# Finding the neighbours of a sparse graph: five per row gathered to the row's own partition, the rest in one edge chunk per tile

## The edit

The search is made another way. TensorE multiplies each block of 256 columns of adj (its upper 16 bits read as bf16) by a diagonal of a power of two of the block's number and sums the 16 blocks, with the column number added, so that each of 256 values codes a block and a column; VectorE takes the eight largest, clears them, takes the eight next, and decodes four tiles at a time. The first five neighbours of a row (KD) are gathered straight to the row's own partition; those beyond five go to one edge chunk of 128 instead of five chunks. Their scores are taken against G directly, and their weights are written as diagonals. A tile has six gathers instead of five, in both layers. Empty places point at an added row of zeros in each table. G's products are made for 16 tiles in the preamble (EARLY) and for the other 16 in the first turns of the loop. The node softmax's reductions across partitions move from GpSimd to TensorE, the bias is added to X by GpSimd, h is kept in G until the product replaces it, LEAD goes from 4 to 5, and there are five gather slots instead of four.

```diff
-NQ = 4
-QC = N // NQ
-SEG_CAP = 8
-L = NQ * SEG_CAP
-CH = 5
-EDGES = CH * P
-LAST = N - 1
-SLOTS = 4
-LSLOTS = 8
-LEAD = 4
+
+BLK = 256
+NBLK = N // BLK
+KD = 5
+TOP = 16
+L = TOP + 4 + 2
+LO = L - KD
+LC = L + LO + 1
+NOWHERE = 1.0e15
+BATCH = 4
+NB = T // BATCH
+LB = 16
+CH = KD + 1
+SLOTS = 5
+RING = 6
+LEAD = 5
 ABUF = 3
 GRP = 8
 GROUPS = [(0, 8), (8, 16), (16, 24), (24, 30), (30, 32)]
 GW = D + 1
+EARLY = 16
+PER_I = 4
+ZTURN = 4
...
+        AH = A[:].bitcast(BF16).rearrange("p b (n two) -> p b n two", two=2)[:, :, :, 1]
...
+                sp.dma_start(t0_t[:, i * GRP:(i + 1) * GRP, :], G[:, i * GRP:(i + 1) * GRP, 0:D]).then_inc(stored0[i], 16)
...
+            def gather(t, table, sems):
+                for c in range(CH):
+                    g.indirect_dma_start(out=HJ[:, t % SLOTS, c, :], out_offset=None, in_=table,
+                                         in_offset=bass.IndirectOffsetOnAxis(ap=NBR[:, t, c:c + 1], axis=0)).then_inc(sems[t % SLOTS], 16)
+
             for t in range(T):
                 nbr.wait(g, t)
                 if t >= SLOTS:
                     zt_ps.wait(g, t - SLOTS)
-                for c in range(CH):
-                    g.indirect_dma_start(out=HJ[:, t % SLOTS, c, :], out_offset=None, in_=table0,
-                                         in_offset=bass.IndirectOffsetOnAxis(ap=NBR[:, t, c:c + 1], axis=0)).then_inc(gath[t % SLOTS], 16)
+                gather(t, table0, gath)
...
-            def find(t, q):
-
-                if q == 0:
-                    v.wait_ge(in_a[t % ABUF], 16 * (t // ABUF + 1))
-                    if t >= LSLOTS:
-                        node.wait(v, t - LSLOTS)
-                found.by(V.max_index(IDX[:, t % LSLOTS, q, :], ones8[:], A[:, t % ABUF, q, :]))
...
+            def top(t):
+                code.wait(v, t)
+                top8.by(V.max(W[:, t, 0:8], bC[t % 2][:, 0:BLK]))
+
+            def clear(t):
+                top8.wait(v, t)
+                cleared.by(V.match_replace(C2[:, t % 2, :], W[:, t, 0:8], bC[t % 2][:, 0:BLK], 0.0))
+
+            def rest(t):
+                cleared.wait(v, t)
+                found.by(V.max(W[:, t, 8:16], C2[:, t % 2, :]))
+
+            def decode(b):
+
+                ts = slice(b * BATCH, (b + 1) * BATCH)
+                ls = slice(b * BATCH % LB, b * BATCH % LB + BATCH)
+                step = lambda k: dec.wait(v, b, k)
+                WU = W[:, ts, :].bitcast(U32)
+                found.wait(v, ts.stop - 1)
+                dec.by(V.tensor_scalar(PT[:, :, 0:TOP], WU[:, :, 0:TOP], 0x7F800000, None, ALU.bitwise_and))
+                step(1)
+                dec.by(V.tensor_tensor(RES[:], W[:, ts, 0:TOP], PT[:, :, 0:TOP].bitcast(F32), ALU.subtract))
+                step(2)
+                for j in range(BATCH):
+                    dec.by(V.max(W[:, b * BATCH + j, TOP:TOP + 8], RES[:, j, :]))
+                step(6)
+                dec.by(V.tensor_scalar(PT[:, :, TOP:], WU[:, :, TOP:TOP + 2], 0x7F800000, None, ALU.bitwise_and))
+                step(7)
+                dec.by(V.tensor_tensor(W[:, ts, TOP + 4:L], W[:, ts, TOP:TOP + 2], PT[:, :, TOP:].bitcast(F32), ALU.subtract))
+                step(8)
+                dec.by(V.tensor_copy(WI[:], W[:, ts, 0:L]))
+                dec.by(V.tensor_scalar(EI[:], WU[:, :, 0:L], 15, 0xFF00, ALU.logical_shift_right, ALU.bitwise_and))
...
+                dec.by(V.scalar_tensor_tensor(LST[:, ls, 0:L], EI[:], -float(135 * BLK + N), WN[:], ALU.add, ALU.add))
+                dec.by(V.reduce_sum(DEG[:, ts], VAL[:, ts, :], AX.X))
+                step(14)
+                dec.by(V.tensor_tensor(DV[:], LST[:, ls, 0:KD], VAL[:, ts, 0:KD], ALU.mult))
+                for j in range(BATCH):
+                    t = b * BATCH + j
+                    ins = V.tensor_tensor_scan(CUM[:, t % LB, :], VAL[:, t, KD:L], VAL[:, t, KD:L], 0.0, ALU.add, ALU.bypass)
+                    if j == BATCH - 1:
+                        ins.then_inc(count.sem, 1)
+                step(16)
+                nbrd.by(V.tensor_scalar(NBR[:, ts, 0:KD], DV[:], float(N), float(N), ALU.add, ALU.min))
...
-                rmat.by(V.tensor_scalar(R[:, t % SLOTS, :], DIST[:], HALF[:, t:t + 1], None, ALU.is_le))
...
+                rmat.by(V.tensor_scalar(R[:, t % RING, :], DIST[:, t % 2, :], HALF[:, t:t + 1], None, ALU.is_le))
...
+            def direct_score(t, k):
+                n = CH * t + k
+                if k == 0:
+                    v.wait_ge(gath[t % SLOTS], 16 * CH * (t // SLOTS + 1))
+                    g_sb.wait(v, t)
+                if n >= 2:
+                    v.wait_ge(score.sem, n - 1)
+                score.by(V.tensor_tensor_reduce(out=prod[:, n % 2], in0=G[:, t, 0:D], in1=HJ[:, t % SLOTS, k, :], scale=1.0, scalar=0.0,
+                                                op0=ALU.mult, op1=ALU.add, accum_out=SD[:, t % RING, k:k + 1]))
+
+            def edge_score(t):
+                n = CH * t + KD
+                gexp.wait(v, t)
+                v.wait_ge(score.sem, n - 1)
+                score.by(V.tensor_tensor_reduce(out=prod[:, n % 2], in0=bG[:, 0:D], in1=HJ[:, t % SLOTS, KD, :], scale=1.0, scalar=0.0,
+                                                op0=ALU.mult, op1=ALU.add, accum_out=SO[:, t % 2:t % 2 + 1]))
+
+            def place_score(t):
                 score.wait(v, t)
-                scm.by(V.tensor_tensor(SM[:, s], MAT[:, s], sc[:, s, :].unsqueeze(2).broadcast_to([P, CH, L]), ALU.mult))
...
+            def diagonal(t, k):
+                if k == 0:
+                    expd.wait(v, t)
+                    if t >= 2:
+                        zt_ps.wait(v, t - 2)
+                diag.by(V.tensor_scalar(DG[:, t % 2, k, :], ident[:], EX[:, t % 2, k:k + 1], None, ALU.mult))
+
+            def edge_weight(t):
+                wt_ps.wait(v, t)
+                wedge.by(V.tensor_tensor_reduce(out=tl[:], in0=WT, in1=MAT[:, t % RING, :], scale=1.0, scalar=0.0,
+                                                op0=ALU.mult, op1=ALU.add, accum_out=WE[:, t % 2:t % 2 + 1]))
+
+            def weighted_matrix(t):
+                wedge.wait(v, t)
+                diag.by(V.tensor_scalar(DG[:, t % 2, KD, :], RT[:, t % RING, :], WE[:, t % 2:t % 2 + 1], None, ALU.mult))
+
...
-            def g_edges(t, j):
-                n = 3 * t + j
-                if n >= 3:
-                    v = n - 3
-                    pe.wait_ge(score.sem, 5 * (v // 3) + min(2 * (v % 3) + 2, CH))
-                for c in range(2 * j, min(2 * j + 2, CH)):
-                    mm = MM(bG[n % 3][:, (c % 2) * D:(c % 2 + 1) * D], R[:, t % SLOTS, c * P:(c + 1) * P], G[:, t, 0:D], start=True, stop=True)
-                gexp.by(mm)
...
+            def codes(t):
+                pe.wait_ge(in_a[t % ABUF], 16 * (t // ABUF + 1))
+                if t >= 2:
+                    cleared.wait(pe, t - 2)
+                MM(bC[t % 2][:, 0:BLK], ones_row[:], iota_row[:], start=True, stop=False)
+                for k in range(NBLK):
+                    mm = MM(bC[t % 2][:, 0:BLK], POW[:, k, :], AH[:, t % ABUF, k * BLK:(k + 1) * BLK], start=False, stop=k == NBLK - 1)
+                code.by(mm)
...
+            def g_edges(t):
+                g_sb.wait(pe, t)
                 if t >= 1:
+                    score.wait(pe, t - 1)
+                gexp.by(MM(bG[:, 0:D], R[:, t % RING, :], G[:, t, 0:D], start=True, stop=True))
...
+            for t in range(EARLY + 1):
+                if t < EARLY:
+                    turn0(t)
                 if t >= 1:
+                    product0(t - 1)
+                n = t * LEAD // EARLY
+                if t < EARLY and (t + 1) * LEAD // EARLY > n:
+                    codes(n)
+            codes(LEAD)
+            pe.wait_ge(in_w, 32)
+            for i in range(T + 6):
+                for t in late(i):
+                    turn0(t)
...
                 for d in range(KC):
-                    MM(b[:, d * P:(d + 1) * P], G[:, t, d * P:(d + 1) * P], ident[:], start=True, stop=False)
-                    for c in range(CH):
-                        mm = MM(b[:, d * P:(d + 1) * P], HJ[:, s, c, d * P:(d + 1) * P], RT[:, s, c, :], start=False, stop=c == CH - 1)
+                    ds = slice(d * P, (d + 1) * P)
+                    MM(bT[t % 2][:, ds], G[:, t, ds], ident[:], start=True, stop=False)
+                    for c in range(KD):
+                        MM(bT[t % 2][:, ds], HJ[:, s, c, ds], ident[:], start=False, stop=False)
+                    mm = MM(bT[t % 2][:, ds], HJ[:, s, KD, ds], RT[:, t % RING, :], start=False, stop=True)
                 y_ps.by(mm)
```

More of the change, by code:

```diff
@@ new lines, in edge_path @@
+        DIST = sb("DIST", [P, 2, P])
+        R = sb("R", [P, RING, P])
+        RT = sb("RT", [P, RING, P])
+        MAT = sb("MAT", [P, RING, LO])
+        tl = sb("tl", [P, LO])
+        js = sb("js", [P, 1])
+        prod = sb("prod", [P, 2, D])
+        SD = sb("SD", [P, RING, KD])
+        SO = sb("SO", [P, 2])
+        SM = sb("SM", [P, 2, LO])
```

(212 more changed lines are left out.)

527 lines of the change are left out of this document (207 added, 320 removed).

## What the kernel has to compute

```python
# x: 4096 x 256 float32; adj: 4096 x 4096, ones with probability 0.000976562 (about 4 in a row)
h = relu(layernorm(x))
e = (h @ edge_w) @ (h @ edge_w).T                  # 4096 x 4096
edge_att = softmax(where(adj > 0, e, -9e15), axis=1)
combined = softmax(h @ node_w, axis=0) * edge_att
x = x + (adj * combined) @ (h @ weight) + bias     # first layer
h = relu(layernorm(x))
A_ = adj + eye(4096)
d = rsqrt(A_.sum(axis=1))
x = x + relu(((A_ * d[:, None] * d[None, :]) @ h) @ W)   # second layer
```

## Where the time went without the edit

| | |
|---|---|
| time, median of 3 runs | 752.19 us (747.15 to 753.59) |
| the profiled execution's own time | 752.81 us |
| its span | 751.0 us |
| PE / DVE / ACT / POOL busy | 598.3 (80%) / 437.3 (58%) / 313.9 (42%) / 312.5 (42%) us |
| DMA | 127.32 MB, mean 170 GB/s |
| first gather of the first layer that the chain shows | 85.08 us |
| gathers of the second layer | first at 500.6 us, last at 726.4 us |
| chain that ended last | PE 61%, DVE 17%, issue 13%, POOL 3%, ACT 2%, DMA 2% |

### Its profile

How to read it: one execution, slowest core, us unless ns; L and a number is a source line. 1 busy time by engine, 2 the same in 40 slices (tenths; PEclk the granted TensorE clock), 3 DMA queues, 4 the chain that set the end, 5 groups by cost and what they waited for, 6 DMA issues and landing times.

```text
span 751.0 us, 10113 instructions
## 1 busy us (share of the span) xinstructions
PE 598.3 (80%) x3340; PEld 515.2 (69%) x3340; DVE 437.3 (58%) x1535; ACT 313.9 (42%) x660; POOL 312.5 (42%) x332
## 2 busy tenths in 40 slices
PE   2677558999999999999999999825648676677745
PEld 1555447888887888888888888715537565566635
DVE  2897879999988999898989575330101111111111
ACT  0688544665657575675565444430101110011101
POOL 0000333433424343333434435027677666676650
PEclk9999567988887988887979799977678588877868
DMA  8947976756656665567742232123343343443331
GB/s 288 368 169 231 371 246 202 278 195 250 243 198 222 221 240 202 197 245 235 260 158 64 69 94 72 56 85 105 97 113 106 107 112 99 124 115 109 108 92 35
DMA packets 50504, 127.32 MB, mean 170 GB/s; under 512 B 6673, under 2 KB 23826, under 8 KB 50450
## 3 DMA queue, kind: packets, MB, share of 16 engines
q1 hardware_dynamic: 35090, 84.68, 31.8%
q0 software_dynamic: 15360, 41.96, 19.1%
HBM read 114.03 MB, written 12.58 MB: 169 GB/s over the span
## 4 chain that ended last, share of the span: by engine, by line
PE 61%; DVE 17%; issue 13%; POOL 3%; ACT 2%; DMA 2%; another core or an unknown queue 1%; POOLq 0%; DVEq 0%; ACTq 0%
PE bank L796 12%; PE bank L714 10%; DVE IDX L318 8%; PE bank L729 6%; PE bank L748 6%; PE bank L739 5%; PE bank L804 5%; PE bank L764 4%; PE bank L758 3%; PE bank L794 3%; PE bank L736 2%; POOL HJ L273 2%; PE bank L735 2%; DVE prod L396 2%; PE bank L696 2%
## 5 line engine op out<-in xcount | busy, mean ns | idle before, releaser
L264 POOL DMA_INDIRECT HJ<-h_rows,NBR x160 | 153.2, 958 | 237.5 <-DVE NBR L381 198.5
L273 POOL DMA_INDIRECT HJ<-h_rows,NBR x160 | 156.6, 979 | 103.8 <-issue 46.0
L318 DVE FIND_INDEX8 IDX<-ones,A 128x8 uint32<-128x1032 f32 x128 | 157.0, 1227 | 0.0
L796 PE MATMUL bank<-RT,HJ 128*128 128x128 f32 x640 | 110.4, 311 | 44.7 <-issue 44.1
L530 DVE TENSOR_TENSOR OT<-Y,X 128x256 f32<-128x256 f32 x32 | 13.7, 429 | 210.1 <-ACT Y L663 136.9
L796 PEld LDWEIGHTS bank<-RT,HJ 128*128 128x128 f32 x640 | 97.3, 222 | 54.0 <-issue 53.6
L545 ACT ACTIVATE junk<-A 128x2048 bf16<-128x2048 f32 x64 | 122.0, 1906 | 0.4 <-DMA A<-in_adj_dram 0.3
L714 PE MATMUL bank<-G,R 128*128 128x256 f32 x320 | 107.6, 500 | 0.0
L657 ACT COPY ZT<-bank 128x256 f32<-128x256 f32 x32 | 11.9, 372 | 197.1 <-remote 158.2
L714 PEld LDWEIGHTS bank<-G,R 128*128 128x128 f32 x320 | 80.7, 262 | 15.0
L396 DVE CUSTOM_DVE_ANT_0 prod<-bank,HJ 128x256 f32<-128x256 f32 x160 | 62.7, 423 | 31.3 <-PE bank L714 25.2
(11 more groups left out here) (104 smaller groups left out, 747.5 us busy)
## 6 DMA issues: line engine op xcount, KB each, us to landing
A<-in_adj_dram SPq DMA_DIRECT2D x32, 2048.0 KB
HJ<-h_rows,NBR POOLq DMA_INDIRECT x320
X<-in_x_dram SPq DMA_DIRECT2D x4, 1024.0 KB, 10.2
h_rows<-HJ SPq DMA_DIRECT2D x4, 1024.0 KB, 5.6
out_dram<-OT SPq DMA_DIRECT2D x32, 128.0 KB
h_rows<-G SPq DMA_DIRECT2D x3, 1024.0 KB
h_rows<-G SPq DMA_DIRECT2D x1, 768.0 KB
EW<-in_L_gnn_edge_w_dram SPq DMA_DIRECT2D x1, 256.0 KB, 2.9
```

The costliest lines, as they stand in the source:

```text
L264: g.indirect_dma_start(out=HJ[:, t % SLOTS, c, :], out_offset=None, in_=table0, in_offset=bass.IndirectOffsetOnAxis(ap=NBR[:, t, c:c + 1], ...
L273: g.indirect_dma_start(out=HJ[:, t % SLOTS, c, :], out_offset=None, in_=table1, in_offset=bass.IndirectOffsetOnAxis(ap=NBR[:, t, c:c + 1], ...
L318: found.by(V.max_index(IDX[:, t % LSLOTS, q, :], ones8[:], A[:, t % ABUF, q, :]))
L796: mm = MM(b[:, d * P:(d + 1) * P], HJ[:, s, c, d * P:(d + 1) * P], RT[:, s, c, :], start=False, stop=c == CH - 1)
```

## Forecast, written ahead of the run

It took full VectorE and TensorE to bound the first-layer loop and GpSimd's gathers the second layer. 751 - 63 (loop and preamble) + 40 (extra gathers) - 10 (fifth slot) = 718 us, 8 in 10 between 688 and 752.

## Timing with the edit

Slower: a run takes 6.8% more time than it did.

The changed kernel takes 801.94 us (median of 10 runs, 794.85 to 810.21), the kernel before in the same session 748.22 us (744.66 to 754.91): a ratio of 1.0679, 95% interval 1.0623 to 1.0734. The ratio is that of the means without two runs of the changed kernel that fell in a slower state of the chip, and so not quite the quotient of the medians. The kernel is slower, 84 us above the forecast and 50 us above the top of its range.

A forecast was written before the change was run, and what follows sets the result against it.

The forecast's parts named there:

- The second layer's price: Second layer, paced by GpSimd: 192 gathers instead of 160 at 1.27 us each, 243 us instead of 203, 40 us given back.
- the rebate: Second layer: the fifth gather slot may save some 10 of 24 us of other waits.
- The loop's term: First-layer loop, first gather to the second layer's: 368 us against 416, from turns of 10, 8, 6 and 7 us.
- I estimate 10 us a turn for VectorE: First-layer loop: VectorE's work per turn after the change, against a turn of 12.9 us before; used for 27 turns.
- The three passes: First-layer loop, VectorE: passes over 256 values replacing four searches (4.9 us a tile), about 1.2 us.
- the six diagonals: First-layer loop, VectorE: six diagonals of 128 columns add about 1.2 us.
- The strongest way in which it would be slower: Loop bound by waits among VectorE, ScalarE, TensorE at 12 us; 32 extra gathers leave 775 us; slower by over 1%: 0.14.
- The preamble: Before the first gather: half of G's products and two GpSimd reductions leave, 70 us instead of 85.
- the search's price: First-layer loop, VectorE: three passes over 256 values replace four searches of 1.23 us, costing about 1.2 us.
- the smaller TensorE work: First-layer loop: four of five edge chunks go (2.8 us for g rows alone); TensorE falls to about 8.5 us a turn.
- the pace of the second layer by the count of gathers: Second layer: GpSimd's gathers set the time, 160 before and 192 after, 1.27 us each.
- The 2 us forecast for the code product's seventeen products: First-layer loop, TensorE: the seventeen bf16 products of the new search put back perhaps 2 us a turn.

## Review

### Why the prediction was wrong

The kernel became 1.0679 times as long, 801.94 us against 748.22, because a tile has six gathers instead of five. In the second layer gathers set the pace before and after the change, and the sixth costs 41.7 us there. In the first layer TensorE was full before (99.1 of 100 us); after the change the loop waits for the gathers, and of the 48 us that it was to give back it gave 12.3. The part before the first gather became 15.4 us longer on top. The forecast had 718 us, faster with a chance of 0.77.

- **The second layer's price, forecast +40 us less 10 for a fifth slot: the price was right, the rebate wrong.** A gather costs 1.42 us there before and after (225.8 us for 159 steps, 271.8 us for 191), so 32 more cost 45 us; the stage grew by 49.0. With only the sixth gather of the second layer taken away again the kernel took 760.26 us. That is 41.7 of the 53.7 us lost, and of the three stages this one lost most. The fifth slot, which was to save 10 of 24 us of waits, saved nothing: they rose to 37.0 us. By the semaphore times GpSimd's stops there end when TensorE's semaphore is raised, 2.3 to 2.4 us after the gathers have stopped, though the product had its records ended some 10 us before. The fifth slot did not take that wait away. This is read from the traces; no run changed the slots alone.
- **The loop's term, forecast -48 us and measured -12.3: the step that failed is "I estimate 10 us a turn for VectorE", taken as the length of a turn.** The saving of work was real, and larger than forecast. VectorE was busy for 76.8 of 110 us with about 10 turns in them, 7.7 us a turn; the terms that the prediction lists for it, taken from its 11.5 busy us a turn before, give 8.3 and not 10. The three passes cost 1.24 us a tile, forecast 1.2; the six diagonals cost 1.8, forecast 1.2. But a steady turn took 11.1 us. TensorE's code product had its records ended 2 to 5 us before its semaphore was raised, which happened 8.55 us after the turn's first gather had begun. Every later product's semaphore came behind it, among them that of the weights for which VectorE stood idle and that of the lists from which the next tile's gathers start, 2.56 us later. With three gathers a tile in the first layer the release came at 4.33 us, a turn took 8.5 us, VectorE was busy for 97.9 of 110 us, and the kernel took 732.62 us, 69 us less. So the six gathers hide the gain of the loop. Whole stage: 403.2 us against 415.5 before and 368 forecast, and 331.6 with three gathers. What the loop would take with five was not run; by 1.44 us less of hold a turn would be 9.7 us, an estimate from the release times of 7.11 and 8.55 us.
- **The strongest way in which it would be slower was named by its effect and not by its cause.** It had a turn of 12 us by waits among VectorE, ScalarE and TensorE, and 775 us. The turn did come out at 11.1 us, but through the gathers, for which the forecast has no term in the first layer. Six of them, 1.25 us from start to start, take 7.5 us of a turn, which would have fitted beside 10 us of VectorE had nothing waited for their end. The measured time lies 27 us above this way's too.
- **The preamble, forecast -15 us: it became 15.4 us longer.** The bias addition moved to GpSimd was left out of the sum altogether. Each of three additions of 4.5 us held a VectorE instruction of 8 columns for 4.2 to 4.4 us, which takes 0.17 us alone. With the additions put after the last h the first gather came at 87.7 us instead of 100.5 and the kernel took 790.54 us, 11.4 less. A first gather at 87.7 us is still 2.6 us above the kernel before and 18 above the forecast. By the trace this lies in the order of the work, which no run changed: the chain of waits has G's first product at 48.0 us, behind the statistics of all 32 tiles, where the kernel before had it at 23.7. That halving the early products gives anything back was not tested by itself.
- **One turn of 27 us was not forecast.** The store of a group of the second table waits for ScalarE in SyncE's queue ahead of a load of adj; the load goes out late and TensorE waits until 336.4 us. It costs 27 - 11 = 16 us by the trace; the kernel before, which stores that group three loads later, has from its third turn on none over 13.7 us. No run took this wait away alone.
- **What was right:** the search's price, the smaller TensorE work (79.3 us in about 10 turns, 8.0 a turn, forecast 8.5, though at a granted clock of 0.91 and not the 0.80 of the stretch that the forecast started from), and the pace of the second layer by the count of gathers. The 2 us forecast for the code product's seventeen products rest on no row of the kernel before; they measured 2.3.

Still open is what holds the product. It is not the read with a step, which left 802.23 us and the release at 8.58 us when it was made plain. It is not the one-row product: without it the release was at 8.67 us. Nor is it bf16 as such: with the prefix product in bf16 that product's semaphore came 0.03 to 0.04 us after its records. In the kernel before a float32 product that reads gathered rows was held until 7.11 us after the first of five gathers, while another float32 product, which reads G, ended in the same part of the turn and was not held. The products held first read what a DMA had written, adj or gathered rows. That alone is not it either: in the changed kernel the product of weights, which reads gathered rows, ended 1.3 to 3.6 us after the first gather and its semaphore came at once. The Trainium skill ("SBUF — State Buffer", section "Who interferes with whom"), writing of the ports of SBUF, has TensorE never wait on anyone. By the semaphore times of these traces its semaphores do come late while gathers are being made, and here the measurement decides; that a port is what they wait for no run shows. That the release moves with the number of gathers is shown; the path by which it reaches TensorE is not.

### What to carry to other kernels

Count the indirect DMAs before the arithmetic: here each costs 1.42 us where they follow one another, and in this loop they also set how late TensorE's semaphores come. A turn's length is not the work of its fullest engine until each wait in it has been looked at, above all one that leads from the gathers back to the next gathers. When work moves to GpSimd, look for VectorE instructions that run beside it, however small. A store that waits ahead of a load in one queue delays that load: here it made one turn of 27 us.

### What the runs showed of the hardware

- TensorE raised semaphores late during a run of gathers: 4.33, 7.11 and 8.55 us after the first of three, five and six, that is 1.4 us for each gather, although the records of the gathers start 1.25 us apart. The records of the held product had ended 1.8 to 5.1 us before with six gathers; the idle time shows as "remote" before the engine that waits.
- In the second layer's long row of gathers the semaphore for which GpSimd stopped was raised 2.3 to 2.4 us after the last gather's end in twelve of 13 stops with six gathers a tile (2.5 to 3.8 us in the 8 stops of the kernel before), though the product's records had ended 9.7 us or more before.
- A VectorE instruction of 8 columns took 4.2 to 4.4 us beside an addition of 4.5 us on GpSimd, and ended with it; it took 0.17 us without it.
- The rate of 1.42 us a gather in a long row of them is slower than the 1.25 us from start to start between stops; the difference is the 13 stops, 37.0 us together.
